# A two-layer graph kernel: 33 of 60 listing rounds of the hub rows placed among the bit unpackings, and an earlier place for the sums of y

## The chip, the cores and the metric

The kernel runs on one core of one Trainium2 chip. The metric is the device time of one execution in microseconds. Five engines work side by side, each through its own queue in order: TensorE (PE in the profile; PEld is its weight load), VectorE (DVE), ScalarE (ACT), GpSimd (POOL) and SyncE (SP, which issues DMAs). Waits are written by hand with semaphores.

## The reference

Inputs are `x` (8192 x 128), a 0/1 matrix `adj` (8192 x 8192) with ones on the diagonal, and the weights. Node i has many neighbours when i is small: the first 128 rows, the hub rows, have by far the most.

```
h = relu(layernorm(x));  H = h @ W.T + b
att = softmax over the neighbours of leaky_relu(A*s + A*r.T)      # layer 0
x1 = x + att @ H
h = relu(layernorm(x1)); y = h @ weight                           # layer 1
p = max(adj @ y + bias, 0)
out[i] = x1[i] + max over the neighbours j of i of p[j]
```

## The kernel before, in words

`adj` is read once, a tile of 128 rows at a time. TensorE packs eight columns into a word, VectorE takes the non-zero words out with MAX8 and MATCH_REPLACE8 and makes lists of neighbours. Rows are sorted by degree within four groups and written as records; 63 ranked tiles of 128 rows then gather their neighbours' rows of `h_table` with indirect DMAs of POOL into `ring`, and attention, layernorm and the product with `weight` give y, which is scattered to `y_table`. In this stage `trec` (12 records of 256 floats per partition) holds the rows' own records. The rows of the first 28 tiles are also kept as packed words in `packed`.

**The dense stage and the sums of y (lines 1571 to 1653).** For the first 28 tiles, adj @ y is a dense product: 7 batches of 4 tiles, 8 blocks of 128 x 8 columns each, so 56 steps. In step n VectorE unpacks eight bit planes (`unpack`, L1571, the instructions at L1580) into one of three bit buffers, and TensorE multiplies with y in three bf16 parts, 24 matmuls of 512 columns (L1225). `unpack(n)` waits until TensorE has finished block n - 3 (`s_bitsfree`). For the other 36 ranked tiles POOL gathers the neighbours' rows of y (`gather_y`, L725; 191 gathers at L732), VectorE sums them (`sum_rows`, L1630: the reduction at L1499, then three small operations, L1639 to L1643), and POOL scatters the sums into `p_table` (`scatter_p`, L736; L739). POOL issues gather tile m, then the scatter of tile m - 3; gather tile m waits for sum m - 4 at least. VectorE's loop is written out in one order: in step n the unpacking, then the sums that `sums_behind(n)` names.

```python
return [m for m in range(len(Y_SLOTS)) if min((sum(Y_SLOTS[:m + 1]) + m + 8) * 9 // 32, DENSE_BATCHES * BLOCKS - 1) == step]
```

Behind each batch ACT applies bias and relu (L978), TensorE transposes (L1211), ACT copies (L985) and SP stores four tiles to `p_table` (L580). When all batches and the neutral row are stored, SP sets `s_ptable`. ACT's first bank loads (L997) wait for it, and so does POOL, which also waits for all blocks, for the scatters, and issues an IOTA (L750) in front of it.

**The final stage.** POOL gathers ten lists of overlong rows (L757) and then, tile by tile, the neighbours' rows of p (`gather_p`, L773: 66 tiles, 560 gathers). VectorE takes the maximum over each tile (`best_of`, L1499, L1729), makes one-hot rows (L1778) with which TensorE brings the results back into the order of the nodes (L1246), and between tiles lists the hub rows' neighbours: `hub_round` (L1673) takes 8 neighbours per row out of a chunk of 1024 columns. A chunk's first round multiplies the chunk of `adj` with the column numbers (L1678, waits for its DMA, L585 or L595); each round is a MAX8 (L1681) and, but for a chunk's last, a MATCH_REPLACE8 (L1684). 18 + 8 + 7 + 6 + 6 + 5 + 5 + 5 = 60 rounds, then 48 picks (`hub_pick`). `hub_work` (L244) spreads them over the tiles in front of tile 47, whose three segment tiles gather what was listed. The column numbers come from the IOTA and a conversion on VectorE (L1659).

Of the kernel before, what the change touches and what calls it, by code (L numbers as in the profile page):

```python
# [7 lines left out]
I32, U32, U16 = mybir.dt.int32, mybir.dt.uint32, mybir.dt.uint16  # L8
ALU, ACT, AX = mybir.AluOpType, mybir.ActivationFunctionType, mybir.AxisListType

P = 128
# [3 lines left out]
WORDS = 1024  # L15
PLANES = N // WORDS
BLOCKS = WORDS // P
# [38 lines left out]
DENSE_BATCHES = DENSE // BATCH  # L56
# [5 lines left out]
HUB_ROUNDS = [18, 8, 7, 6, 6, 5, 5, 5]  # L62
HUB_LIST = 8 * sum(HUB_ROUNDS)
HUB_KEEP = 384
GSTEP = 32
BUFS = 4
CHUNKS = 4
# [62 lines left out]
Y_SLOTS = A_SLOTS[DENSE_FROM:]  # L130
# [106 lines left out]

def sums_behind(step):

    return [m for m in range(len(Y_SLOTS)) if min((sum(Y_SLOTS[:m + 1]) + m + 8) * 9 // 32, DENSE_BATCHES * BLOCKS - 1) == step]  # L240

def hub_work(n):  # L244

    rounds = sum(HUB_ROUNDS)
    work = [2] * rounds + [1] * (HUB_KEEP // 8)
    ready = [sum(work) * min(sum(C_SLOTS[1:m + 2]) / sum(C_SLOTS[1:HUB_AT - 10]), 1) for m in (n - 1, n)]
    return [r for r in range(len(work)) if (n == 0 or sum(work[:r + 1]) > ready[0]) and sum(work[:r + 1]) <= ready[1]]

def build(nc, x, adj, W0, b0, a_s, a_r, W1, b1, out):
    ctx = ExitStack()
    with ctx:
# [6 lines left out]
        def sem(name):  # L260
# [13 lines left out]
        a_buf = sb("a_buf", [P, 2, N])  # L274
# [7 lines left out]
        hub_in = [wbuf[:, i * WORDS:(i + 1) * WORDS] for i in range(2)]  # L282
        rec_all = [sb(f"rec_all{i}", [P, max(n * (LISTS + LIST + w) for _, n, w in GROUPS[i::2])]) for i in range(2)]
        rec = [rec_all[g % 2][:, 0:n * (LISTS + LIST + w)].rearrange("p (n c) -> p n c", n=n)
               for g, (_, n, w) in enumerate(GROUPS)]
# [3 lines left out]
        trec = sb("trec", [P, RECORDS, LISTS])  # L289
# [12 lines left out]
            "p (u d) -> p u d", d=D) for j in range(2)] for i in range(2))  # L302
        hub_max = a_buf[:, 1, 0:HUB_CLASSES[0][2] * D].rearrange("p (s d) -> p s d", d=D)
        hub_out = a_buf[:, 1, HUB_CLASSES[0][2] * D:(HUB_CLASSES[0][2] + 1) * D]
        hub_iota_i = a_buf[:, 1, 2 * WORDS:3 * WORDS].bitcast(I32)
        hub_iota = a_buf[:, 1, 3 * WORDS:4 * WORDS]
        hub_list = a_buf[:, 1, 4 * WORDS:4 * WORDS + HUB_LIST]
        hub_keep = a_buf[:, 1, 5 * WORDS:5 * WORDS + HUB_KEEP]
        hub_slots = a_buf[:, 1, 6 * WORDS:6 * WORDS + HUB_KEEP].bitcast(U32)
        dense_acc = a_buf[:, 0, :].rearrange("p (t d) -> p t d", d=D)  # L310
        dense_x1 = xs
# [55 lines left out]
        V = sb("V", [P, WORDS])  # L367
# [39 lines left out]
        hub_over = sb("hub_over", [P, PLANES])  # L407
# [55 lines left out]
        s_own, s_bits, s_bitsfree, s_relu, s_ptr, s_prow = (  # L463
            sem(n) for n in ("s_own", "s_bits", "s_bitsfree", "s_relu", "s_ptr", "s_prow"))
        s_pst = [sem(f"s_pst{i}") for i in range(2)]
        s_hubin = [sem(f"s_hubin{i}") for i in range(2)]
        s_iota, s_chunk, s_slots, s_segst, s_segin = (sem(n) for n in ("s_iota", "s_chunk", "s_slots", "s_segst",
                                                                       "s_segin"))
# [21 lines left out]
        def _(sp):  # L490
# [59 lines left out]
            def load_words(c):  # L550
                sp.dma_start(words_in[c % 2], packed[c * BATCH:(c + 1) * BATCH, :, :].rearrange(
                    "u p n -> p u n")).then_inc(s_wordsin[c % 2], 16)
# [22 lines left out]
            for c in range(DENSE_BATCHES):  # L575
                if c + 2 < DENSE_BATCHES:
                    sp.wait_ge(s_bits, (c + 1) * BLOCKS)
                    load_words(c + 2)
                sp.wait_ge(s_prow, c + 1)
                sp.dma_start(p_table[c * BATCH * P + 1:(c + 1) * BATCH * P + 1, :].rearrange(  # L580
                    "(u p) d -> p u d", p=P), hT[c % 2][:]).then_inc(s_pst[c % 2], 16)
            sp.dma_start(p_table[0:1, :], lowest_row[:]).then_inc(s_lowst, 16)
            sp.wait_ge(s_bitsfree, DENSE_BATCHES * BLOCKS)
            for c in range(2):
                sp.dma_start(hub_in[c], adj[0:P, c * WORDS:(c + 1) * WORDS]).then_inc(s_hubin[c], 16)  # L585
            for i in range(2):
                sp.wait_ge(s_pst[i], 16 * len(range(i, DENSE_BATCHES, 2)))
            sp.wait_ge(s_lowst, 16)
# [1 line left out]
            sp.wait_ge(s_overmax, 2)  # L590
            for g in range(len(GROUPS)):
                sp.dma_start(over_top[:, g, :], over_max[g * TOP:(g + 1) * TOP, :]).then_inc(s_overtop, 16)
            for c in range(2, PLANES):
                sp.wait_ge(s_chunk, c - 1)
                sp.dma_start(hub_in[c % 2], adj[0:P, c * WORDS:(c + 1) * WORDS]).then_inc(s_hubin[c % 2], 16)  # L595

            sp.wait_ge(s_slots, 1)
# [57 lines left out]
        def _(pool):  # L655
# [3 lines left out]
            for m in (ident[:], w0_rhs[:, 0:D]):  # L659
                pool.affine_select(out=m, in_=m, compare_op=ALU.not_equal, fill=1.0, base=0,  # L660
                                   pattern=[[-1, P]], channel_multiplier=1).then_inc(s_c1, 1)
# [8 lines left out]
                               pattern=[[1, P]], channel_multiplier=-1).then_inc(s_c1, 1)  # L670
# [65 lines left out]
            def scatter_p(m):  # L736
                g, i, _ = RANKED[DENSE_FROM + m]
                pool.wait_ge(s_ysum, m + 1)
                pool.indirect_dma_start(p_table, bass.IndirectOffsetOnAxis(srec_u[g][:, i, ROW1:ROW1 + 1], 0),  # L739
                                        y_save[:, m, :], None).then_inc(s_pscat, 16)  # L740

            for m in range(len(Y_SLOTS)):
                gather_y(m)
                if m >= 3:
                    scatter_p(m - 3)
            for m in range(len(Y_SLOTS) - 3, len(Y_SLOTS)):
                scatter_p(m)

            pool.wait_ge(s_bitsfree, DENSE_BATCHES * BLOCKS)
            pool.iota(hub_iota_i, pattern=[[1, WORDS]], base=0, channel_multiplier=0).then_inc(s_iota, 1)  # L750
            pool.wait_ge(s_ptable, 1)
            pool.wait_ge(s_doubled, 2)
            pool.wait_ge(s_pscat, 16 * len(Y_SLOTS))
# [529 lines left out]
        def _(dve):  # L1283
            own_steps = itertools.count(1)
# [345 lines left out]
            def sum_rows(m):  # L1630
                k, at = Y_SLOTS[m], Y_AT[m]
                g, i, _ = RANKED[DENSE_FROM + m]
                row = squares[:]
                dve.wait_ge(s_rows[m % BUFS], Y_COUNT[m])
                if m > 0:
                    dve.wait_ge(s_ysum, m)
                over_slots(row, at, k, ALU.add).then_inc(s_own, 1)
                dve.wait_ge(s_own, next(own_steps))
                dve.scalar_tensor_tensor(row, y_save[:, m, :], srec[g][:, i, OWN:OWN + 1], row, ALU.mult, ALU.add).then_inc(s_own, 1)  # L1639
                dve.wait_ge(s_own, next(own_steps))  # L1640
                dve.tensor_tensor(row, row, b1_rep[:], ALU.add).then_inc(s_own, 1)
                dve.wait_ge(s_own, next(own_steps))
                dve.tensor_scalar(y_save[:, m, :], row, 0.0, None, ALU.max).then_inc(s_ysum, 1)  # L1643

            dve.wait_ge(s_b1, 32)
            for n in range(DENSE_BATCHES * BLOCKS):
                if n >= len(FIRST_BITS):
                    unpack(n)
                for s in LATER_SPLITS.get(n, ()):
                    split_y(s)  # L1650
                for m in sums_behind(n):
                    sum_rows(m)
            for g in range(2, NG):
                lists = srec_u[g][:, :, LIST:]
                dve.tensor_scalar(lists, lists, 0.5, None, ALU.mult)
            dve.drain().then_inc(s_doubled, 1)
            dve.wait_ge(s_bitsfree, DENSE_BATCHES * BLOCKS)
            dve.wait_ge(s_iota, 1)
            dve.tensor_copy(hub_iota, hub_iota_i)  # L1659
            for g, (a, n, _) in enumerate(GROUPS):  # L1660
                for j in range(GROUP_HOTS[g]):
                    at = hot_column(g, 0, j)
# [6 lines left out]
            dve.drain()  # L1669
            dve.tensor_scalar(none_col[:, 1:T], none_col[:, 1:T], 0.5, LOWEST, ALU.is_lt, ALU.mult)  # L1670
            dve.drain()

            def hub_round(n):  # L1673
                c = [i for i in range(PLANES) if sum(HUB_ROUNDS[:i]) <= n][-1]
                r = n - sum(HUB_ROUNDS[:c])
                if r == 0:
                    dve.wait_ge(s_hubin[c % 2], 16 * (c // 2 + 1))
                    dve.scalar_tensor_tensor(V[:], hub_iota, float(c * WORDS + 1), hub_in[c % 2], ALU.add, ALU.mult).then_inc(s_chunk, 1)  # L1678
                    dve.wait_ge(s_chunk, c + 1)
                best = hub_list[:, 8 * n:8 * n + 8]  # L1680
                dve.max(best, V[:]).then_inc(s_own, 1)  # L1681
                dve.wait_ge(s_own, next(own_steps))
                if r < HUB_ROUNDS[c] - 1:
                    dve.match_replace(V[:], best, V[:], 0.0).then_inc(s_own, 1)  # L1684
                    dve.wait_ge(s_own, next(own_steps))
                else:
                    dve.tensor_scalar(hub_over[:, c:c + 1], best[:, 7:8], 0.0, None, ALU.is_gt)

            def hub_pick(n):
                best = hub_keep[:, 8 * n:8 * n + 8]  # L1690
                dve.max(best, hub_list).then_inc(s_own, 1)
                dve.wait_ge(s_own, next(own_steps))
                if n < HUB_KEEP // 8 - 1:
                    dve.match_replace(hub_list, best, hub_list, 0.0).then_inc(s_own, 1)  # L1694
                    dve.wait_ge(s_own, next(own_steps))
                else:
                    dve.tensor_copy(hub_slots, hub_keep)
                    dve.tensor_scalar(hub_list[:, 0:HUB_KEEP], hub_keep, 0.0, 0.0, ALU.is_gt, ALU.add,
                                      accum_out=hub_step[:, 0:1]).then_inc(s_own, 1)
# [87 lines left out]
            rounds = sum(HUB_ROUNDS)  # L1787
# [74 lines left out]
```

## Time and profile before

| what | value |
|---|---|
| median of 3 runs | 2263.07 us (2261.94 to 2264.63) |
| the profiled execution | 2259.59 us, span 2257.8 us |
| mean granted clock of TensorE | 0.768 |
| VectorE busy | 1498.2 us (66%) |
| POOL busy | 1422.3 us (63%) |
| TensorE busy (matmul) | 1240.6 us (55%) |
| chain that ended last, by engine | POOL 36%, PE 19%, issue 15%, DMA 13%, DVE 9% |

The span runs from the first to the last instruction; the execution's own time is 1.8 us longer. The chain is followed back from the last instruction to whatever released each step. The dense stage lies from about 1180 to 1480 us, the final stage from about 1503 us to the end.

### The profile page before, as it was taken

The page shows a single profiled execution, that of the slowest core. Times are in us where ns is not written, and L with a number is a line of the kernel's source. Part 1 is how long each engine was busy: PE and PEld are TensorE (multiplying, and loading weights), DVE is VectorE, ACT ScalarE, POOL GpSimd, SP SyncE. Part 2 cuts the span into 40 slices and gives each one's busy share as a digit, 9 for nine tenths or more (in the row PEclk, how much of TensorE's full clock was granted, in tenths as well). Part 3 has the DMA queues.
Part 4 walks back from the last instruction along what each step waited for, and adds up shares of the span by engine and source line. Part 5 has one row for each costly group of instructions (what it writes and reads, how often), then busy time and mean ns, then how long its engine had stood idle before and what let it go on. Part 6 is the DMA issues. An engine that isn't in the chain of part 4 may idle for free.

```text
span 2257.8 us, 18555 instructions
## 1 busy us (share of the span) xinstructions
PE 1240.6 (55%) x5026; PEld 654.1 (29%) x5093; DVE 1498.2 (66%) x3498; ACT 464.0 (21%) x1561; POOL 1422.3 (63%) x1465
## 2 busy tenths in 40 slices
PE   3675426663555646642559999923651223683057
PEld 1442114431343313332544444411220101231023
DVE  6988888998655655436358555636795878972154
ACT  0552125531233414551550000000000000000000
POOL 0010377754577757668747756677777777777774
PEclk8888767877877777765779999966775556896578
DMA  9999968989996899942443222142122321211232
GB/s 345 409 379 396 413 190 318 365 343 336 377 392 244 315 391 391 398 172 59 117 146 107 80 83 69 54 92 60 52 69 62 98 79 52 80 52 53 63 94 61
DMA packets 165882, 443.40 MB, mean 196 GB/s; under 512 B 32658, under 2 KB 95941, under 8 KB 132878
## 3 DMA queue, kind: packets, MB, share of 16 engines
q1 hardware_dynamic: 83102, 307.91, 35.8%
q0 software_dynamic: 49360, 108.63, 17.2%
q10 hardware_dynamic: 33312, 25.63, 3.7%
q8 instruction: 43, 0.70, 0.1%
q14 instruction: 65, 0.53, 0.1%
HBM read 404.00 MB, written 37.98 MB: 196 GB/s over the span
## 4 chain that ended last, share of the span: by engine, by line
POOL 36%; PE 19%; issue 15%; DMA 13%; DVE 9%; ACT 3%; SPq 3%; DVEq 0%; ACTq 0%; POOLq 0%
POOL ring L699 12%; PE psV L1225 11%; POOL rec_all L773 11%; POOL ring L773 9%; DMA a_buf<-in_adj 8%; PE psV L1052 3%; SPq L494 2%; POOL records L685 2%; DMA ring<-h_table,srec 1%; DMA srec<-records 1%; PE psH L1108 1%; ACT hn L796 1%; DVE squares L1499 1%; DVE a_buf L1694 1%; PE psH L1090 1%
## 5 line engine op out<-in xcount | busy, mean ns | idle before, releaser
L699 POOL DMA_INDIRECT ring<-h_table,srec x505 | 495.7, 982 | 214.0 <-issue 151.8
L1052 PE MATMUL psV<-a_buf,bit_ident 128*128 128x512 bf16 x1024 | 321.6, 480 | 202.4 <-DMA a_buf<-in_adj 173.6
L773 POOL DMA_INDIRECT rec_all<-p_table,srec x325 | 322.8, 993 | 99.0 <-issue 96.3
L1246 PE MATMUL psV<-a_buf,trec 128*128 128x512 f32 (+1 forms) x398 | 232.3, 735 | 219.9 <-DVE trec L1729 102.9
L1052 PEld LDWEIGHTS psV<-a_buf,bit_ident 128*128 128x128 bf16 x1024 | 115.7, 116 | 391.0 <-issue 281.2
L732 POOL DMA_INDIRECT ring<-y_table,srec x191 | 185.3, 970 | 60.8 <-issue 58.4
L1246 PEld LDWEIGHTS psV<-a_buf,trec 128*128 128x128 f32 x398 | 92.0, 241 | 358.5 <-issue 160.4
L1225 PE MATMUL psV<-rec_all,a_buf 128*128 128x512 bf16 x869 | 194.1, 379 | 1.0
L1108 PE MATMUL psH<-ring,ident 128*128 128x128 f32 x1010 | 152.2, 314 | 71.0 <-DVE trec L1494 37.3
L773 POOL DMA_INDIRECT ring<-p_table,srec x154 | 149.5, 970 | 46.9 <-issue 46.6
L1246 PE MATMUL psH<-a_buf,trec 128*128 128x512 f32 x124 | 79.4, 774 | 167.4 <-DVE trec L1499 126.7
L1108 PEld LDWEIGHTS psH<-ring,ident 128*128 128x128 f32 x1010 | 146.5, 228 | 81.6 <-issue 67.7
L1484 DVE SCALAR_TENSOR_TENSOR e_sc<-e_sc 128x6 f32<-128x6 f32 (+18 forms) x63 | 10.5, 167 | 179.1 <-ACT e_sc L849 178.7
L865 ACT ACTIVATE ring<-ring,prob 128x128 f32<-128x128 f32 x423 | 128.5, 388 | 1.5
L1017 ACT ACTIVATE hn<-psV 128x512 f32<-128x512 f32 (+1 forms) x12 | 6.9, 588 | 555.2 <-PE psV L1246 413.8
L1225 PEld LDWEIGHTS psV<-rec_all,a_buf 128*128 128x128 bf16 x888 | 86.9, 98 | 103.9
L674 POOL DMA_DIRECT2D h_table<-stage x16 | 12.3, 766 | 162.1 <-ACT rs_col L814 162.1
L1580 DVE TENSOR_SCALAR rec_all<-a_buf 128x512 uint16<-128x512 uint16 x296 | 69.3, 304 | 66.9 <-PE psV L1225 66.9
L1225 PE MATMUL psV<-wbuf,a_buf 128*128 128x512 bf16 x447 | 104.1, 388 | 4.7 <-DVE wbuf L1580 3.1
L1499 DVE TENSOR_REDUCE trec<-ring 128x128 f32<-128x3456 f32 (+7 forms) x9 | 40.5, 4504 | 99.4 <-DMA ring<-p_table,w_aug 58.1
L685 POOL DMA_INDIRECT records<-rec_all,rank x63 | 60.9, 967 | 70.0 <-DVE rank L1472 51.4
L709 POOL DMA_INDIRECT y_table<-trec,srec x63 | 63.7, 1011 | 59.3 <-ACT trec L901 40.6
(258 smaller groups left out, 2418.2 us busy)
## 6 DMA issues: line engine op xcount, KB each, us to landing
a_buf<-in_adj SPq DMA_DIRECT2D x256, 1024.0 KB
ring<-h_table,srec POOLq DMA_INDIRECT x505
trec<-records ACTq DMA_DIRECT2D x63, 128.0 KB, 3.9
packed<-wbuf ACTq DMA_DIRECT2D x28, 256.0 KB, 7.4
a_buf<-packed SPq DMA_DIRECT2D x7, 1024.0 KB, 5.5
rec_all<-p_table,srec POOLq DMA_INDIRECT x325
h_table<-stage POOLq DMA_DIRECT2D x16, 258.0 KB, 7.6
a_buf<-r_row SPq DMA_DIRECT2D x1, 4096.0 KB, 18.6
```

The costliest lines, as they stand in the source:

```text
L685: pool.indirect_dma_start(records[g], bass.IndirectOffsetOnAxis(rank[:, g, i:i + 1], 0), rec[g][:, i, :], None).then_inc(s_rec, 16)
L699: pool.indirect_dma_start(ring[:, A_AT[q] + j, :], None, h_table, bass.IndirectOffsetOnAxis(srec_u[g][:, i, LIST + j:LIST + j + 1], 0)).th ...
L709: pool.indirect_dma_start(y_table, bass.IndirectOffsetOnAxis(srec_u[g][:, i, ROW1:ROW1 + 1], 0), trec[:, q % RECORDS, :], None).then_inc(s ...
L732: pool.indirect_dma_start(ring[:, Y_AT[m] + j, 0:D], None, y_table.rearrange("n (two d) -> (n two) d", two=2), bass.IndirectOffsetOnAxis(s ...
L773: pool.indirect_dma_start(ring[:, at + j, 0:D] if at < RING else side[:, at - RING + j, :], None, p_table, bass.IndirectOffsetOnAxis(slot, ...
L865: act.activation(row, row, ACT.Copy, scale=prob[q % 2][:, j:j + 1])
L1052: last = pe.matmul(psV[n % 2][:, h * BANK:(h + 1) * BANK].rearrange("p (g n) -> p g n", n=P), bit_ident[:, k, :], rows[:, :, k, :], start= ...
L1108: pe.matmul(psH[q % 2][:, 0:D], ident[:], ring[:, A_AT[q] + j, 0:D], start=(j == 0), stop=False)
L1225: last = pe.matmul(psA[c % 2], y_part[part][:, at:at + D], bit_rows[(c * BLOCKS + i) % 3][:, k, :], start=(i == 0 and k == 0 and part == 0 ...
L1246: pe.matmul(psO[b % len(psO)][:, 0:width], results[:, n % RESULTS, :], hot[:, c % HOT, at:at + width], start=(ranked_tile(n) == FIRST[g]), ...
L1499: return dve.tensor_reduce(to, rows.rearrange("p s d -> p d s"), AX.X, op)
L1580: last = dve.tensor_scalar(bit_rows[n % 3][:, k, :].bitcast(U16).rearrange("p (u n) -> p u n", n=P), words_in[c % 2][:, :, b * P:(b + 1) * ...
```

## The change

Three chunks of the listing (18 + 8 + 7 = 33 rounds) go into VectorE's loop of the dense stage: round r stands in step 10 + r * 46 // 33, behind that step's unpacking and sums. Their chunks of `adj`, the column numbers and the list lie in `trec`, which the attention no longer uses there. SP loads the three chunks in batches 0, 1 and 4. The IOTA is issued behind gather tile 1, the conversion stands in step 6. `sums_behind` divides by 5 instead of multiplying by 9/32. The other 27 rounds and the picks stay in the final stage.

```diff
+EARLY_CHUNKS = 3
+EARLY_LOAD = [0, 1, 4]
+EARLY_ROUNDS = sum(HUB_ROUNDS[:EARLY_CHUNKS])
...
 def sums_behind(step):
-    return [m for m in range(len(Y_SLOTS)) if min((sum(Y_SLOTS[:m + 1]) + m + 8) * 9 // 32, DENSE_BATCHES * BLOCKS - 1) == step]
+    return [m for m in range(len(Y_SLOTS)) if min((sum(Y_SLOTS[:m + 1]) + m + 8) // 5, DENSE_BATCHES * BLOCKS - 1) == step]
+def early_rounds(step):
+    return [r for r in range(EARLY_ROUNDS) if 10 + r * (DENSE_BATCHES * BLOCKS - 10) // EARLY_ROUNDS == step]
 def hub_work(n):
-    rounds = sum(HUB_ROUNDS)
+    rounds = sum(HUB_ROUNDS) - EARLY_ROUNDS
...
-    return [r for r in range(len(work)) if ...]
+    return [EARLY_ROUNDS + r for r in range(len(work)) if ...]
...
+        t_flat = trec[:].rearrange("p r c -> p (r c)")
+        early_in = t_flat[:, 0:WORDS]
+        hub_iota_i = early_in.bitcast(I32)
+        hub_iota = t_flat[:, WORDS:2 * WORDS]
+        hub_list = t_flat[:, 2 * WORDS:2 * WORDS + HUB_LIST]
+        hub_keep = t_flat[:, 2 * WORDS + HUB_LIST:2 * WORDS + HUB_LIST + HUB_KEEP]
...
                     load_words(c + 2)
+                for h in range(EARLY_CHUNKS):
+                    if c == EARLY_LOAD[h]:
+                        sp.wait_ge(s_chunk, h + 1)
+                        sp.dma_start(early_in, adj[0:P, h * WORDS:(h + 1) * WORDS]).then_inc(s_hubin[h % 2], 16)
                 sp.wait_ge(s_prow, c + 1)
...
-            for c in range(2):
-                sp.dma_start(hub_in[c], adj[0:P, c * WORDS:(c + 1) * WORDS]).then_inc(s_hubin[c], 16)
+            for c in range(EARLY_CHUNKS, EARLY_CHUNKS + 2):
+                sp.dma_start(hub_in[c % 2], adj[0:P, c * WORDS:(c + 1) * WORDS]).then_inc(s_hubin[c % 2], 16)
...
                     scatter_p(m - 3)
+                if m == 1:
+                    pool.iota(hub_iota_i, pattern=[[1, WORDS]], base=0, channel_multiplier=0).then_inc(s_iota, 1)
...
             pool.wait_ge(s_bitsfree, DENSE_BATCHES * BLOCKS)
-            pool.iota(hub_iota_i, pattern=[[1, WORDS]], base=0, channel_multiplier=0).then_inc(s_iota, 1)
...
                 for m in sums_behind(n):
                     sum_rows(m)
+                if n == 6:
+                    dve.wait_ge(s_iota, 1)
+                    dve.tensor_copy(hub_iota, hub_iota_i).then_inc(s_chunk, 1)
+                for r in early_rounds(n):
+                    hub_round(r)
```

`hub_round` itself moves in front of this loop; it reads `early_in` for a chunk below 3 and counts `s_chunk` one higher, for the conversion.

## Rows read from the trace of the kernel before

**Rows 1.** Busy time by stretch: us, PE, PEld, DVE, ACT, POOL busy (x), PEclk, DMA, GB/s.

```profile
1200.00:1480.00 280.00, 277.64 (x1270) 127.63 (x1296) 175.90 (x560) 7.73 (x13) 193.26 (x199) 0.99 0.26 74
1480.00:1503.20 23.20, 0.66 (x4) 0.42 (x4) 8.37 (x29) 1.26 (x2) 17.04 (x18) 0.59 0.51 152
...
1515.88:2235.40 719.52, 303.70 (x551) 124.59 (x552) 475.92 (x660) 7.06 (x12) 549.17 (x560) 0.69 0.24 67
```

**Rows 2.** Waits from 1510 us to the end: waiter <- releaser: us, times, longest.

```profile
POOL rec_all L773 <- DVE trec L1729: 2.4, 8, 0.3
```

**Rows 3.** The chain that ended last, 1458 to 1506: start us, us, what.

```profile
1458.78 0.44 PE psT L1211 x4
1459.22 5.19 PE psV L1225 x24
...
1494.77 3.51 DMA ring<-y_table,srec
...
1503.20 1.12 POOL a_buf L757
```

**Rows 4.** Timeline of ACT behind the last block: start, us, what [idle before].

```profile
1479.97 0.69 ACT L978 ACTIVATE hn<-psV,b_col 128x512 f32<-128x512 f32 x1 [20.12 <-PE psV L1225]
...
1484.46 0.42 ACTq L997 DMA_DIRECT2D a_buf<-y_table  x1
```

**Rows 5.** Waits, 1160 to 1560 us.

```profile
DVE rec_all L1580 <- PE psV L1225: 66.9, 30, 3.7
...
POOL p_table L739 <- DVE rec_all L1643: 29.9, 12, 5.3
DVE wbuf L1580 <- PE psV L1225: 29.6, 16, 3.4
```

**Rows 6.** Timelines of DVE and POOL around a chunk's first round.

```profile
1538.68 1.20 DVE L1678 SCALAR_TENSOR_TENSOR V<-a_buf,wbuf 128x1024 f32<-128x1024 f32 x1
1539.92 1.23 DVE L1681 MAX8 a_buf<-V 128x8 f32<-128x1024 f32 x1
...
1542.51 1.23 DVE L1681 MAX8 a_buf<-V 128x8 f32<-128x1024 f32 x1
...
1538.62 2.09 POOL L773 DMA_INDIRECT rec_all<-p_table,srec  x1 [0.30 <-issue]
1541.02 0.94 POOL L773 DMA_INDIRECT rec_all<-p_table,srec  x1 [0.30 <-issue]
```

**Rows 7.** Timelines of POOL and DVE, 1494 to 1503.

```profile
1501.06 0.99 POOL L750 IOTA a_buf<- 128x1024 int32 x1
...
1498.30 0.42 DVE L1499 TENSOR_REDUCE squares<-ring 128x128 f32<-128x256 f32 x1 [2.27 <-DMA ring<-y_table,srec]
...
1499.47 0.23 DVE L1643 TENSOR_SCALAR rec_all<-squares 128x128 f32<-128x128 f32 x1
```

**Rows 8.** The loads of chunks of adj at L595.

```profile
DMA to landing us min/median/max: 3.4/3.4/3.5
```

**Rows 9.** Timeline of DVE: unpackings without a sum between, and two sums.

```profile
1391.04 1.87 DVE L1580 TENSOR_SCALAR rec_all<-a_buf 128x512 uint16<-128x512 uint16 x8 [3.26 <-PE psV L1225]
1396.22 1.82 DVE L1580 TENSOR_SCALAR wbuf<-a_buf 128x512 uint16<-128x512 uint16 x8 [3.31 <-PE psV L1225]
...
1466.10 1.25 DVE L1499 TENSOR_REDUCE squares<-ring 128x128 f32<-128x640 f32 x1
...
1468.42 1.03 DVE L1499 TENSOR_REDUCE squares<-ring 128x128 f32<-128x512 f32 x1
```

**Rows 10.** POOL by stretch, two stretches without a wait: us, busy (x), PEclk, DMA, GB/s.

```profile
1184.17:1304.78 120.61, 91.97 (x94) 0.99 0.34 99
1368.33:1448.50 80.17, 61.10 (x63) 1.00 0.29 71
```

**Rows 11.** PE by stretch, around its one idle time in the dense stage.

```profile
1197.80:1200.93 3.13, 0.00 (x1) 1.00 0.55 133
1200.93:1207.80 6.87, 6.87 (x25) 0.75 0.54 127
```

More of the change, by code:

```diff
@@ L238, in sums_behind @@
 def sums_behind(step):
-    return [m for m in range(len(Y_SLOTS)) if min((sum(Y_SLOTS[:m + 1]) + m + 8) * 9 // 32, DENSE_BATCHES * BLOCKS - 1) == step]
+    return [m for m in range(len(Y_SLOTS)) if min((sum(Y_SLOTS[:m + 1]) + m + 8) // 5, DENSE_BATCHES * BLOCKS - 1) == step]
+def early_rounds(step):
+    return [r for r in range(EARLY_ROUNDS) if 10 + r * (DENSE_BATCHES * BLOCKS - 10) // EARLY_ROUNDS == step]
 def hub_work(n):
-    rounds = sum(HUB_ROUNDS)
+    rounds = sum(HUB_ROUNDS) - EARLY_ROUNDS
     work = [2] * rounds + [1] * (HUB_KEEP // 8)
     ready = [sum(work) * min(sum(C_SLOTS[1:m + 2]) / sum(C_SLOTS[1:HUB_AT - 10]), 1) for m in (n - 1, n)]
-    return [r for r in range(len(work)) if (n == 0 or sum(work[:r + 1]) > ready[0]) and sum(work[:r + 1]) <= ready[1]]
+    return [EARLY_ROUNDS + r for r in range(len(work)) if (n == 0 or sum(work[:r + 1]) > ready[0]) and sum(work[:r + 1]) <= ready[1]]
 def build(nc, x, adj, W0, b0, a_s, a_r, W1, b1, out):
@@ L304, in build @@
         hub_out = a_buf[:, 1, HUB_CLASSES[0][2] * D:(HUB_CLASSES[0][2] + 1) * D]
[L305 to L308, printed above, removed]
+        t_flat = trec[:].rearrange("p r c -> p (r c)")
[4 more added lines that the diff above has]
+        hub_keep = t_flat[:, 2 * WORDS + HUB_LIST:2 * WORDS + HUB_LIST + HUB_KEEP]
         hub_slots = a_buf[:, 1, 6 * WORDS:6 * WORDS + HUB_KEEP].bitcast(U32)
@@ L592, in _ @@
                 sp.dma_start(over_top[:, g, :], over_max[g * TOP:(g + 1) * TOP, :]).then_inc(s_overtop, 16)
-            for c in range(2, PLANES):
-                sp.wait_ge(s_chunk, c - 1)
+            for c in range(EARLY_CHUNKS + 2, PLANES):
+                sp.wait_ge(s_chunk, c)
                 sp.dma_start(hub_in[c % 2], adj[0:P, c * WORDS:(c + 1) * WORDS]).then_inc(s_hubin[c % 2], 16)
@@ L1643, in sum_rows, with hub_round @@
                 dve.tensor_scalar(y_save[:, m, :], row, 0.0, None, ALU.max).then_inc(s_ysum, 1)
+            def hub_round(n):
+                c = [i for i in range(PLANES) if sum(HUB_ROUNDS[:i]) <= n][-1]
+                r = n - sum(HUB_ROUNDS[:c])
+                if r == 0:
+                    dve.wait_ge(s_hubin[c % 2], 16 * (c // 2 + 1))
+                    dve.scalar_tensor_tensor(V[:], hub_iota, float(c * WORDS + 1),
+                                             early_in if c < EARLY_CHUNKS else hub_in[c % 2], ALU.add, ALU.mult).then_inc(s_chunk, 1)
+                    dve.wait_ge(s_chunk, c + 2)
+                best = hub_list[:, 8 * n:8 * n + 8]
+                dve.max(best, V[:]).then_inc(s_own, 1)
+                dve.wait_ge(s_own, next(own_steps))
+                if r < HUB_ROUNDS[c] - 1:
+                    dve.match_replace(V[:], best, V[:], 0.0).then_inc(s_own, 1)
+                    dve.wait_ge(s_own, next(own_steps))
+                else:
+                    dve.tensor_scalar(hub_over[:, c:c + 1], best[:, 7:8], 0.0, None, ALU.is_gt)
             dve.wait_ge(s_b1, 32)
@@ L1657, in _ @@
             dve.wait_ge(s_bitsfree, DENSE_BATCHES * BLOCKS)
-            dve.wait_ge(s_iota, 1)
-            dve.tensor_copy(hub_iota, hub_iota_i)
             for g, (a, n, _) in enumerate(GROUPS):
@@ L1671, in _ @@
             dve.drain()
[L1673 to L1687, printed above, removed]
             def hub_pick(n):
```

## Prediction

> **What bounds the kernel now.** I read the views from the coarse to the fine: busy time by stretch, the waits, the chain, then the timelines of single engines.
>
> The busy time by stretch [rows 1] splits what the change touches in three. From 1200 to 1480 us TensorE is busy 277.6 of 280: the dense product (L1225), which VectorE feeds with unpacked bits. From 1480 to 1503.2 TensorE does nothing and VectorE 8.4 us; only POOL works. From 1515.9 to 2235.4 POOL holds 560 gathers in 719.5 us, one each 1.285 us, while VectorE is busy 476 of 719 and TensorE 304. The waits of that last stretch [rows 2] show POOL idle for nothing but its own issue, plus 2.4 us behind VectorE. So the final stage is a queue of gathers on POOL, and how busy VectorE is beside it costs nothing. The end stands a fixed time behind the moment when POOL may begin it, which is the first of the ten gathers of L757, at 1503.20.
>
> What lets it begin? The chain [rows 3] runs through TensorE to 1464.4, then leaves it for VectorE's sums and the last y gathers on POOL, the scatters of their sums, and L757. TensorE's product was finished at 1479.97, and ACT's bank loads, which wait for the same mark as L757 (s_ptable), are issued at 1484.46 [rows 4]. So the y gathers make the start 1503.2 - 1484.5 = 18.7 us later than TensorE would. They are late since POOL waited 29.9 us for sums that VectorE does late (L739 behind L1643) [rows 5]. In the same stretch VectorE waited 66.9 + 29.6 = 96.5 us for TensorE to free a bit buffer. This is the slack in which the change puts work.
>
> **The change, part by part.** *Rounds out of the final stage.* A round is 1.23 us of MAX8 and then a MATCH_REPLACE8, 2.59 us from one MAX8 to the next; a chunk's first also has the multiplication of L1678, 1.24 us from its start to the MAX8 [rows 6]. 33 rounds, three of them without a replacement (2.59 - 1.23 = 1.36 less), and three chunk starts are 33 x 2.59 - 3 x 1.36 + 3 x 1.24 = 85.1 us of VectorE. The final stage gives them back for nothing, as POOL is its bound. One thing POOL may get: the gather beside the first chunk start took 2.09 us where the next took 0.94 [rows 6]. Three such starts move to a stretch where, by the sum below, POOL sets the end too, so at most 3 x 1.15 = 3.4 us change places. I count zero, and keep 3.4 us on both sides for the range.
>
> *Iota and conversion.* The IOTA (0.99 us [rows 7]) leaves POOL's queue behind the last scatter and goes in among the gathers, in front of gather tile 2: 1.3 us with the 0.30 between two instructions of POOL [rows 6]. The conversion goes into step 6, behind which VectorE still waits for rows, so the end does not see it.
>
> *Early loads.* Three DMAs of 512 KB on SP, in front of the p_table stores. Behind SP's waits on s_chunk stand only those stores and the next word loads. The first goes out behind the conversion of step 6, and a load of this kind lands within 3.5 us [rows 8]; its round comes in step 10, four unpackings and a sum later, some 10 us. Cost nothing; if the cover went, 3.5 us once.
>
> *Sums of y.* This is the term that decides. A step is one unpacking and one block of 24 matmuls, 5.18 us at TensorE's pace: VectorE's unpackings that wait for TensorE start at 1391.04 and 1396.22 [rows 9]. The old rule put 32/9 = 3.6 POOL operations into a step, the new one 5. POOL did 94 operations in its first 120.6 us and 63 in the 80.2 us in which it waited for nobody [rows 10], 1.283 and 1.273 us each; I take 1.28. In 5.18 us it does four, and five take 6.4 us. So the new rule asks for rows before they are there. VectorE's queue is in order: a sum that waits for its rows holds the unpacking behind it, and TensorE, at most three bit buffers behind, starves. Besides, from step 10 on an average step has an unpacking of 1.85 us, 0.9 sums of about 2.3 us (the two sums that start at 1466.10 and 1468.42 [rows 9]) and 0.7 rounds of 2.6 us: 5.8 us, more than 5.18 without any wait. Both say that the slack of 96.5 us does not hold.
>
> **The sum** follows from the last sum. By the rule (191 + 35 + 8) // 5 = 46, it stands in step 46, and the unpackings 47 to 55 stand behind it.
> - POOL starts at 1184.17 [rows 10]. Until the last gather it has 190 gathers and 32 scatters ahead of it: 222 x 1.28 = 284.2, and 1.3 for the iota: the last gather starts at 1469.7.
> - In the trace the last gather's sum starts 3.53 us behind it (1494.77, 1498.30), and a sum of two rows takes 1.4 [rows 3, 7]: done at 1474.6.
> - Step 46 also holds round 26, a chunk's first: 1538.68 to 1542.51, 3.83 us [rows 6]: 1478.4. Unpacking 47: 1.85 us [rows 9]: 1480.3.
> - Now nine blocks are left to TensorE, 9 x 5.18 = 46.6, with one group of transposes of 0.44 [rows 3]: 1527.4. VectorE's steps 47 to 55, with 1.85 us and at most a round, keep ahead.
> - Step 46 takes 6.4 us of gathers and 3.8 of the round, block 46 only 5.18, so TensorE idles some 5 us before block 47. In the trace an idle time of 3.13 us was followed by 24 matmuls that took 6.87 us until the next group, instead of 5.18, at a mean granted clock of 0.75, so half of the time at the lower level (1.2 of 2.4 GHz) [rows 11]; over the whole stretch behind 1200 the pace is that of the full level [rows 1, 9]. That adds 1.7: 1529.1.
> - Relu, transposes, store and mark take 4.5 us, 1479.97 to 1484.46 [rows 4]: L757 can begin at 1533.6 instead of 1503.2, **30.4 us later**. The y scatters end about 1479 and no longer matter.
>
> Everything behind moves by that. The profiled execution took 2259.6 us (span 2257.8), 3.5 us under the median of the runs; set on the median, 2263.1 + 30.4 = **2293.5 us**.
>
> *The clock in the steps before 47.* TensorE has a gap in most of these steps, and a fall like the one of [rows 11] may follow some. Where a step is 6.4 us by POOL, a block of 6.87 instead of 5.18 mostly fills the gap behind it, so the falls before 47 are hidden and the sum keeps its 1.7. If none were hidden, 36 steps (11 to 46) would pay 1.7 each: +61 us, the second rival. The Trainium skill ("TensorE: Matmul & The Clock Gate", section "HAM oscillation — how this bites in real kernels") speaks for that rival: it says that idle gaps of TensorE that come back with each tile make its clock fall each time, so that the price is paid per gap and not once; by it alone the time would be some 2354 us.
>
> *Bounds.* Pace of POOL: at its bare 1.25 us (0.94 and 0.30 idle [rows 6]) the sum falls by 6.7. Clock: 0 to 3.4. Chunk starts: -3.4 to +3.4. A late load: 3.5. Together +20 to +38, which is 2283 to 2302.
>
> **Rivals.**
> 1. *Faster: the slack holds.* VectorE's rounds fill only its waits, TensorE ends at 1480, the gathers are no longer held and end about 1475, and L757 starts at 1484.6: -18.6 us, 2244.5. For it: 96.5 us of waits against 85.1 of rounds, and a chain that goes through held gathers. Against: it needs every sum's rows to be there when its step comes, so five operations in 5.18 us, a pace under 1.04 us each; POOL was at 1.28 in 157 operations. Chance 0.06.
> 2. *Much slower: the clock's falls are paid.* Either at each gap, +61 us, 2354; or the nine blocks from 47 on run at the lower level, twice 5.18 us each: +46.6, less the 1.7 counted, 2338. Against the first: POOL's pace sets the steps, and a slower block fits into them. Against the second: in the trace the lower level held for half of a block's time while TensorE had work [rows 11], and nothing stops TensorE in these nine. Chance 0.03.
> 3. *No change.* TensorE ends near 1498 and the two effects cancel: L757 near 1503, 2263. It needs the last sums to be some 30 us earlier than POOL's pace allows, or the nine blocks to be only three. Chance 0.04.
> 4. *The rounds were the cost.* If VectorE's load in the final stage did hold POOL, taking 85 us away would shorten it; the waits there allow 2.4 us at most [rows 2]. It is inside the range.
>
> **How the numbers follow.** The forecast with its bounds has 0.87. It rests on a queue in order and on counts, the durations are all in the trace, and so it takes most of the chance. What a measurement of this kernel can tell from no change is about 0.2%, 4.5 us. Faster: rival 1, 0.06. Same: rival 3, 0.04. Slower: 0.87 + 0.03 = 0.90. The range of the forecast alone, 2283 to 2302, leaves out little more than the rivals; I keep it.
>
> **What the profile after would show.** Right: L1225 with gaps of some us in front of many blocks between 1250 and 1480, waiting for L1580; VectorE's sums (L1499) waiting 30 us or more for the y gathers; POOL's waits for sums near zero, its last y gather near 1470; TensorE busy without a gap for the last nine blocks and done near 1529; L757 near 1533; from there to the end the same 755 us as now. Wrong: TensorE still done at 1480 (rival 1), the granted clock at one half over the last blocks (rival 2), or a final stage whose length changes by more than 4 us, which would say that POOL was not its only bound.

## The result, and the profile after

The changed kernel took 2295.06 us (median of 7 runs, 2292.81 to 2300.66), the kernel before 2261.72 us (8 runs, 2257.99 to 2264.63): 1.0151 times as long, 95% interval 1.0137 to 1.0166. It is slower by 33 us; the forecast was 2293.5, in a range of 2283 to 2302.

Its lines are moved: L1240 is the dense matmul (L1225 before), L1595 the unpacking (L1580), L1514 the reductions (L1499), L746 and L753 the y gathers and the scatters of sums (L732, L739), L772 the overlong gathers (L757), L1665, L1669 and L1672 a round's three instructions, L1012 ACT's first bank load (L997).

The profiled execution has a span of 2285.9 us. First the waits from 1160 to 1590 us (us in total, times, longest):

```profile
POOL a_buf L772 <- SPq L603: 58.4, 1, 58.4
...
DVE squares L1514 <- DMA ring<-y_table,srec: 41.6, 16, 7.1
...
PE psV L1240 <- DVE rec_all L1595: 21.5, 9, 5.4
...
PE psV L1240 <- DVE wbuf L1595: 15.5, 6, 4.5
...
DVE rec_all L1595 <- PE psV L1240: 6.9, 3, 3.4
...
DVE wbuf L1595 <- PE psV L1240: 1.6, 2, 1.1
...
POOL p_table L753 <- DVE rec_all L1658: 1.3, 4, 0.4
...
POOL ring L746 <- DVE rec_all L1658: 0.3, 1, 0.3
```

Set against [rows 5], the waits have changed sides. VectorE hardly waits for TensorE (96.5 us before, 6.9 + 1.6 = 8.5 now); TensorE waits 21.5 + 15.5 = 37 us for VectorE's unpackings (3.1 before). POOL hardly waits for sums (29.9 us at its scatters before, 1.3 now); VectorE waits 41.6 us for POOL's gathers (15.9 before). And where the final stage began as soon as the last scatter had landed, POOL now stands idle for 58.4 us until SP's mark says that the dense product is stored.

Next the timeline of VectorE in step 46 and at the start of step 47:

```profile
1471.53 0.42 DVE L1514 TENSOR_REDUCE squares<-ring 128x128 f32<-128x256 f32 x1 [3.52 <-DMA ring<-y_table,srec]
...
1472.84 1.22 DVE L1665 SCALAR_TENSOR_TENSOR V<-trec 128x1024 f32<-128x1024 f32 x1
1474.10 1.23 DVE L1669 MAX8 trec<-V 128x8 f32<-128x1024 f32 x1
1475.36 0.09 DVE L1672 MATCH_VALUE_LOAD V<-trec,V 128x8 f32 x1
1475.44 1.21 DVE L1672 MATCH_REPLACE8 V<-trec,V 128x1024 f32<-128x1024 f32 x1
1476.68 1.70 DVE L1595 TENSOR_SCALAR rec_all<-a_buf 128x512 uint16<-128x512 uint16 x8
```

This is the queue in order: the last sum waits 3.52 us for its rows, then come the sum, round 26 with its chunk start, and only then unpacking 47. On TensorE's timeline the same moment looks like this:

```profile
1467.70 5.34 PE L1240 MATMUL psV<-rec_all,a_buf 128*128 128x512 bf16 x24
1478.44 1.03 PE L1240 MATMUL psV<-rec_all,a_buf 128*128 128x512 bf16 x2 [5.40 <-DVE rec_all L1595]
1479.70 6.40 PE L1240 MATMUL psV<-rec_all,a_buf 128*128 128x512 bf16 x21 [0.22 <-issue]
1485.93 5.34 PE L1240 MATMUL psV<-wbuf,a_buf 128*128 128x512 bf16 x24
```

5.40 us idle, then block 47, and behind it eight more at full pitch until 1528. The end of the stage, in the timelines of ACT and of POOL (the pair that answers to [rows 3, 4]):

```profile
1528.01 0.69 ACT L993 ACTIVATE hn<-psV,b_col 128x512 f32<-128x512 f32 x1 [20.12 <-PE psV L1240]
...
1532.48 0.42 ACTq L1012 DMA_DIRECT2D a_buf<-y_table  x1
```

```profile
1468.02 0.94 POOL L746 DMA_INDIRECT ring<-y_table,srec  x1 [0.30 <-issue]
...
1473.20 1.69 POOL L753 DMA_INDIRECT p_table<-rec_all,srec  x1 [0.40 <-DVE rec_all L1658]
1533.26 0.97 POOL L772 DMA_INDIRECT a_buf<-p_table,words  x1 [58.36 <-SPq L603]
```

On the clocks of the two executions the last y gather is 26.8 us earlier than before (1494.77), and the first overlong gather 30.1 us later (1503.20). But the first y gather began at 1184.17 in the one and at 1180.59 in the other; counted from it, the last y gather is 23.2 us earlier and the first overlong gather 33.7 us later. What POOL won with its gathers, the nine blocks behind the last sum took, and more. Busy time by stretch shows both halves (us, PE, PEld, DVE, ACT, POOL busy, PEclk, DMA, GB/s), to be held against [rows 1]:

```profile
1200.00:1480.00 280.00, 242.84 (x1045) 106.69 (x1065) 232.35 (x588) 6.42 (x10) 210.40 (x213) 0.94 0.28 82
...
1545.91:2263.50 717.59, 304.78 (x552) 125.10 (x553) 394.21 (x561) 7.06 (x12) 547.24 (x560) 0.69 0.24 65
```

In the dense stage TensorE falls from 277.6 to 242.8 us of 280 and VectorE rises from 175.9 to 232.4. In the final stage VectorE falls from 476 to 394 us, and the 560 gathers take 717.6 us where they took 719.5: 82 us less of VectorE bought 2 us at most.

### The profile page after: what moved, and what is told of

It reads as the page before. It is cut to its first block, busy times and chain, and to the rows that moved or that the text cites. A ratio compares the mean times of both kernels' runs of the same rounds, so it can differ in the third digit from the quotient of the medians.

```text
span 2285.9 us, 18580 instructions
## 1 busy us (share of the span) xinstructions
PE 1244.6 (54%) x5026; PEld 643.9 (28%) x5093; DVE 1494.4 (65%) x3498; ACT 463.7 (20%) x1561; POOL 1423.4 (62%) x1465
## 4 chain that ended last, share of the span: by engine, by line
POOL 52%; issue 20%; DMA 10%; PE 7%; DVE 5%; ACT 2%; SPq 2%; DVEq 0%; POOLq 0%; ACTq 0%
POOL ring L713 17%; POOL rec_all L788 14%; POOL ring L788 9%; POOL ring L746 7%; DMA a_buf<-in_adj 5%; POOL records L699 3%; PE psV L1240 2%; PE psV L1067 2%; DMA ring<-h_table,srec 2%; SPq L504 2%; POOL y_table L723 1%; DMA srec<-records 1%; POOL p_table L753 1%; PE psH L1123 1%; DMA rec_all<-p_table,srec 1%
## 5 line engine op out<-in xcount | busy, mean ns | idle before, releaser
L746 POOL DMA_INDIRECT ring<-y_table,srec x191 | 187.4, 981 | 60.4 <-issue 60.1
L1240 PE MATMUL psV<-rec_all,a_buf 128*128 128x512 bf16 x869 | 203.1, 390 | 22.9 <-DVE rec_all L1595 21.5
L1123 PE MATMUL psH<-ring,ident 128*128 128x128 f32 x1010 | 146.9, 307 | 72.0 <-DVE trec L1509 37.8
L1123 PEld LDWEIGHTS psH<-ring,ident 128*128 128x128 f32 x1010 | 141.7, 221 | 81.9 <-issue 67.7
L1499 DVE SCALAR_TENSOR_TENSOR e_sc<-e_sc 128x6 f32<-128x6 f32 (+18 forms) x63 | 10.6, 168 | 179.5 <-ACT e_sc L864 179.2
L1240 PEld LDWEIGHTS psV<-rec_all,a_buf 128*128 128x128 bf16 x888 | 87.9, 100 | 134.4 <-issue 21.5
L1514 DVE TENSOR_REDUCE trec<-ring 128x128 f32<-128x3456 f32 (+7 forms) x9 | 40.5, 4503 | 127.3 <-DMA ring<-p_table,srec 69.2
L1240 PE MATMUL psV<-wbuf,a_buf 128*128 128x512 bf16 x447 | 110.7, 406 | 17.1 <-DVE wbuf L1595 15.5
L1514 DVE TENSOR_REDUCE trec<-rec_all 128x128 f32<-128x1152 f32 (+13 forms) x21 | 46.8, 2228 | 109.9 <-DMA rec_all<-p_table,srec 83.4
L723 POOL DMA_INDIRECT y_table<-trec,srec x63 | 64.6, 1026 | 60.4 <-ACT trec L916 39.6
```

Of the source, the lines that this page charges most:

```text
L723: pool.indirect_dma_start(y_table, bass.IndirectOffsetOnAxis(srec_u[g][:, i, ROW1:ROW1 + 1], 0), trec[:, q % RECORDS, :], None).then_inc(s ...
L746: pool.indirect_dma_start(ring[:, Y_AT[m] + j, 0:D], None, y_table.rearrange("n (two d) -> (n two) d", two=2), bass.IndirectOffsetOnAxis(s ...
L1123: pe.matmul(psH[q % 2][:, 0:D], ident[:], ring[:, A_AT[q] + j, 0:D], start=(j == 0), stop=False)
L1240: last = pe.matmul(psA[c % 2], y_part[part][:, at:at + D], bit_rows[(c * BLOCKS + i) % 3][:, k, :], start=(i == 0 and k == 0 and part == 0 ...
L1514: return dve.tensor_reduce(to, rows.rearrange("p s d -> p d s"), AX.X, op)
```

## The experiments

Two theories were set against each other. Theory A is the forecast's: the *place of the sums* decides, as a sum that waits for POOL holds the unpackings behind it, and each block behind the last sum costs its 5.18 us after it. Theory B, the forecast's second argument (5.8 us of VectorE in a step): *VectorE's load* decides, the 85 us of rounds starve TensorE wherever the sums stand.

The moment of the first y gather differs between executions, from 1180.6 to 1194.0 us, with nothing in front of it changed, and the ends move with it. So beside the times stands the stretch from the first y gather to the first overlong gather, and from there to the end, from each profile:

| kernel | time to before (95%) | first y to first overlong gather, us | from there to the end, us |
|---|---|---|---|
| before | 1 | 319.0 | 754.6 |
| the change | 1.0151 (1.0137 to 1.0166) | 352.7 | 752.6 |
| rounds_alone | 0.9995 (0.9986 to 1.0005) | 319.5 | 754.8 |
| sums_alone | 1.0125 (1.0108 to 1.0141) | 344.5 | 753.9 |
| six_a_step | 1.0267 (1.0248 to 1.0286) | 385.2 | 755.2 |
| four_a_step | 0.9919 (0.9907 to 0.9931) | 301.3 | 753.7 |
| four_sums_alone | 0.9913 (0.9900 to 0.9927) | 299.8 | 754.4 |
| double_max | 1.0000 (0.9990 to 1.0009) | 318.9 | 752.0 |

The last column stays between 752.0 and 755.2 in all of them. All that the edits did happened in the middle one.

**The rounds without the new place of the sums** (rounds_alone):

```diff
 # the changed kernel, sums_behind; the rest of the line is left out
-(sum(Y_SLOTS[:m + 1]) + m + 8) // 5
+(sum(Y_SLOTS[:m + 1]) + m + 8) * 9 // 32
```

> The change with the old place of the sums (9/32), so the 33 rounds, the early loads, the IOTA and the conversion alone. Theory A (the place of the sums): the last sums stand in step 55 again and behind them no block, the y gathers end near 1500 us, the first overlong gather starts within 3 us of 1503, so the time is that of before, 2258 to 2264 us. Theory B (VectorE's load): 85 us of rounds starve TensorE whatever the sums do; TensorE has gaps in the dense stage and the time is 2280 us or more.

Measured 2265.36 against 2266.28 us of before in the same runs: no difference, as theory A had it (both a few us above the first set of runs, and above the 2258 to 2264 expected, so the ratio counts; in the profile the y gathers began 4.3 us later than in that of before, and the stretch is the same within 0.5 us). Its waits, 1160 to 1600 us:

```profile
POOL p_table L753 <- DVE rec_all L1658: 25.7, 11, 5.1
...
DVE rec_all L1595 <- PE psV L1240: 10.4, 11, 1.9
...
DVE wbuf L1595 <- PE psV L1240: 3.8, 3, 2.4
...
PE psV L1240 <- DVE wbuf L1595: 2.6, 2, 2.1
...
PE psV L1240 <- DVE rec_all L1595: 1.5, 1, 1.5
```

This is slack being used: VectorE's waits for TensorE fall from 96.5 to 14.2 us, and TensorE still hardly waits (4.1 us). Theory B falls: at the old place of the sums 33 rounds do fit among the unpackings. They bring nothing there either.

**The new place of the sums without the rounds** (sums_alone):

```diff
 # the kernel before, sums_behind; the rest of the line is left out
-(sum(Y_SLOTS[:m + 1]) + m + 8) * 9 // 32
+(sum(Y_SLOTS[:m + 1]) + m + 8) // 5
```

> The kernel before with the new place of the sums (5 operations a step), no round moved. Theory A: the last sum still stands in step 46 and is done when POOL's pace allows, near 1473 us; nine blocks behind it, so TensorE ends near 1524 and the time is 24 us above before, 2283 to 2290; 95 us of VectorE's time go into waits for gathers. Theory B: without the rounds VectorE has slack, TensorE ends near 1480, and the time is that of before or up to 18 us less.

Measured 2294.94 against 2266.28 us, 1.0125 or 28 us slower (25.5 by the stretch, 24 expected). The time itself lies above the 2283 to 2290 expected, mostly as before was slower in these runs too. The waits of the same window:

```profile
DVE squares L1499 <- DMA ring<-y_table,srec: 102.4, 32, 11.9
...
PE psV L1225 <- DVE rec_all L1580: 21.0, 9, 4.8
...
PE psV L1225 <- DVE wbuf L1580: 14.2, 8, 4.0
```

With no round in the stage, VectorE waits 32 times for the rows of its 36 sums, 102 us in all, and TensorE waits 35 us for unpackings that stand behind those sums. So the one number 5 makes most of the loss: 25.5 of the change's 33.7 us in the stretch. The other 8.2 are what the rest of the change adds once the queue is held. The last y gather starts 287.4 us behind the first, not 284.1: the IOTA is 1.3 of these 3.3 us, and two gathers that a chunk start stretched are 1.6 (last section). The first overlong gather starts 65.2 us behind the last y gather, not 60.4, of which round 26 in step 46 is 3.8.

**Six operations a step** (six_a_step), the dose of theory A raised:

```diff
# the changed kernel, the same expression
-(sum(Y_SLOTS[:m + 1]) + m + 8) // 5
+(sum(Y_SLOTS[:m + 1]) + m + 8) // 6
```

> The change with six operations a step instead of five. Theory A: the last sum is done at the same moment (POOL's pace), but in step 39, so 16 blocks stand behind it instead of 9: seven more of 5.18 us, 36 us, less 1 us as no chunk starts in that step: 2325 to 2333. Theory B: VectorE's work is the same, the time stays at that of the change, 2290 to 2300.

Measured 2328.28 us (2325.06 to 2332.68), 1.0267 of before. VectorE's work is the same as in the change, and the loss is almost twice as large. The last sum, in step 39, and the round and unpacking behind it:

```profile
1477.53 0.42 DVE L1514 TENSOR_REDUCE squares<-ring 128x128 f32<-128x256 f32 x1 [1.68 <-DMA ring<-y_table,srec]
...
1478.84 1.22 DVE L1669 MAX8 trec<-V 128x8 f32<-128x1024 f32 x1
...
1481.42 1.70 DVE L1595 TENSOR_SCALAR rec_all<-a_buf 128x512 uint16<-128x512 uint16 x8
```

and TensorE's blocks 40 and 41, the first two behind it:

```profile
1483.27 10.52 PE L1240 MATMUL psV<-rec_all,a_buf 128*128 128x512 bf16 x48 [0.29 <-DVE rec_all L1595]
```

The sum starts 290.2 us behind the first y gather (1187.3), in the change 290.9 (1180.59 to 1471.53): POOL's pace sets it in both. Behind it stand 16 blocks instead of 9, and the stretch grows by 32.5 us against the change. I expected 35: the account had left out that TensorE hardly idled before the last run of blocks this time (0.29 us instead of 5.40), so the 2.3 us that the clock cost at block 47 of the change did not recur. In the times the step is 26 us by the ratios; the two were measured against before on different occasions, and why the step is smaller there was not settled.

**Four operations a step** (four_a_step), the pace that POOL has. The offset goes from 8 to 12, which puts each sum one step later:

```diff
# the changed kernel, the same expression
-(sum(Y_SLOTS[:m + 1]) + m + 8) // 5
+(sum(Y_SLOTS[:m + 1]) + m + 12) // 4
```

> The change with four operations a step, (sum + m + 12) // 4, the rounds still among the unpackings. Theory A: a step of 5.18 us holds four POOL operations of 1.28, so the sums find their rows, TensorE has no gap of more than 2 us behind step 8 and ends near 1480, the y gathers end near 1480 too, the first overlong gather starts at 1484 to 1488: 15 to 19 us under before, 2242 to 2247. Theory B: the rounds still starve TensorE, 2275 or more.

Measured 2249.77 against 2266.28 us: 16.5 us faster by these medians, 18 by the ratio of 0.9919 and 17.8 by the stretch, where 15 to 19 were expected. The time itself is above the 2242 to 2247 expected, again as before was slower in these runs. The waits:

```profile
DVE wbuf L1595 <- PE psV L1240: 4.6, 3, 2.4
DVE squares L1514 <- DMA ring<-y_table,srec: 4.0, 2, 3.3
POOL a_buf L772 <- SPq L603: 3.4, 1, 3.4
POOL p_table L753 <- DVE rec_all L1658: 3.3, 3, 2.1
```

Between POOL, VectorE and TensorE no line waits more than 5 us in the whole stage. The y gathers and the dense product end within 5 us of each other (last y gather at 1484.95, the last block done at 1489.40), and the final stage starts 301.3 us behind the first gather.

**Four a step without the rounds** (four_sums_alone): the same formula in the kernel before.

> The kernel before with the sums at four operations a step, (sum + m + 12) // 4, and no round moved. Theory A (the place of the sums sets when the final stage begins, and the rounds are free on either side): from the first y gather to the first overlong gather 301 us as with the rounds moved, the time 0.9915 to 0.9935 of before, equal to four_a_step within 3 us. Rival (the rounds out of the final stage are worth something): four_a_step is faster than this one by more than 4 us, so this ratio is 0.995 or more.

Measured 2246.37 against 2265.27 us, 0.9913 (0.9915 to 0.9935 expected), and 0.9919 with the rounds moved: the same within the intervals, and 1.4 us apart by the stretch. With four operations a step the rounds are free in the dense stage, and their absence is worth nothing in the final stage. Both versions beat both kernels of this case; this one is the smaller edit.

**Every MAX8 twice** (double_max), VectorE's load in the final stage raised:

```diff
 # the kernel before, hub_round
+dve.max(best, V[:]).then_inc(s_own, 1)
+dve.wait_ge(s_own, next(own_steps))
 dve.max(best, V[:]).then_inc(s_own, 1)
 dve.wait_ge(s_own, next(own_steps))
```

> The kernel before with every MAX8 of the listing's 60 rounds issued twice: 75 us more of VectorE in the final stage, the result of each round the same. If POOL's queue of gathers alone sets that stage, the time stays within 3 us of before (ratio 0.9985 to 1.0015) and POOL's waits for VectorE stay under 6 us. If VectorE's load counts there, up to 75 us slower, 1.005 or more.

Measured 1.0000 (0.9990 to 1.0009). Its stretch of the final stage by busy time, and POOL's only wait for VectorE in it:

```profile
1515.88:2235.40 719.52, 301.42 (x548) 124.19 (x549) 547.11 (x717) 7.06 (x12) 548.25 (x563) 0.68 0.27 67
```

```profile
POOL rec_all L773 <- DVE trec L1731: 2.1, 7, 0.3
```

VectorE is busy 547 us of this window instead of 476, and nothing behind it is later. POOL's queue alone sets the stage.

## Why the prediction was right, point by point

- *The final stage is POOL's queue, and 85 us less of VectorE are worth nothing there.* Shown from both sides: rounds out (rounds_alone, 0.9995) and load doubled (double_max, 1.0000).
- *Five operations a step are more than POOL's pace.* Shown by sums_alone, and by four_a_step, where four find their rows.
- *The last sum in step 46, nine blocks behind it.* Shown by six_a_step. The terms of the sum, forecast and measured: last y gather behind the first 285.5 and 287.4 us; its sum begun 3.53 and 3.51 us later; sum 1.4 and 1.3; round 26 3.83 and 3.84; unpacking 1.85 and 1.76 (1476.68 to TensorE's 1478.44); nine blocks with transposes and the clock 48.8 and 49.6 (1478.44 to 1528.01); to the first overlong gather 4.5 and 5.25. Together 349.4 and 352.7.
- *Mis-sized terms.* Two stand out. POOL needed 1.289 us an operation, not 1.28: each of two chunk starts on VectorE stretched the gather beside it (last section), where the forecast had counted zero in the sum and kept the term for the range. And for the start of L757 I had read ACT's bank load, which waits for the same mark; POOL was 0.78 us later (1532.48, 1533.26). Of the 3.3 us by which the profiled stretch exceeded the sum these two make 2.7. The nine blocks add 0.8, mostly the clock (2.3 us for the 1.7 forecast). The forecast's bounds are also added up wrongly: by its own terms they give +18.6 to +39.0 us, not +20 to +38.
- *The slack does not hold, since a step averages 5.8 us of VectorE.* This half of the argument was weak, though its number was near: between unpackings 11 and 47 of the changed kernel (1240.71 to 1476.68) VectorE was busy 193.25 of 235.97 us, 5.4 us a step. With the sums at the old place the rounds did fit (TensorE waited 4.1 us), and without any round the new place lost 25.5 us. It is the waits for rows that used most of the slack up; what else was changed, the rounds above all, added 8.2 of 33.7 us. What the load would cost with five operations a step and all rows in time, no run shows.
- *The clock.* TensorE's clock fell behind several idle times, and the falls ahead of block 47 were hidden, as forecast: POOL, which set the moment of the last sum, waited for sums 1.6 us in all. But the idle times were fewer than forecast: TensorE waited in front of 12 of the 36 blocks 11 to 46, not of most, so the second rival's price of 36 falls was too high as well. The lines are in the last section.
- *The rivals.* Rival 1 (2244.5 us, the slack holds) is the time that four_a_step reaches by its ratio: its mechanism was sound but for the number of operations a step, which is what the forecast had held against it. Rival 3 needed the effects to cancel, and they did not.

## What to carry to other kernels

Before work is put into an engine's idle time, look at what its queue holds there in order: a wait for a slower producer takes the slack, and everything behind that wait, however short, is late by what the buffers do not cover (102 us of such waits in sums_alone left TensorE waiting 35). Place a consumer's steps by the producer's measured pace (here 1.28 us an operation against a step of 5.18 us, so four and not five), and count what still stands behind the last of them. And ask first whether the stage that is relieved is bound by the engine that is relieved; doubling its load there answers that in one run.

## What the hardware showed that was not expected

A chunk's multiplication on VectorE (SCALAR_TENSOR_TENSOR, two float32 operands in SBUF, 1.22 us) stretches POOL's indirect DMA beside it, and MAX8 and MATCH_REPLACE8 do not (in the kernel before, gathers beside nothing but these two took 0.94 to 0.95 us). In the changed kernel, timelines of VectorE and of POOL:

```profile
1401.44 1.22 DVE L1665 SCALAR_TENSOR_TENSOR V<-trec 128x1024 f32<-128x1024 f32 x1
1402.70 1.23 DVE L1669 MAX8 trec<-V 128x8 f32<-128x1024 f32 x1
```

```profile
1400.42 0.94 POOL L746 DMA_INDIRECT ring<-y_table,srec  x1 [0.30 <-issue]
1401.67 1.81 POOL L746 DMA_INDIRECT ring<-y_table,srec  x1 [0.30 <-issue]
1403.79 0.94 POOL L746 DMA_INDIRECT ring<-y_table,srec  x1 [0.30 <-issue]
```

1.81 us instead of 0.94; at the chunk start of step 10 it was 1.70, and the scatter at 1473.20 took 1.69. At all 16 chunk starts of the two profiles, before and after, the DMA that was running when the multiplication ended came to its own end 0.81 to 0.83 us later. The Trainium skill ("SBUF — State Buffer", section "SBUF: two separate sides") describes one port pair to SBUF that VectorE and GpSimd share by an exclusive lock; VectorE takes it for a whole operation in a 2-port perf mode, or with two SBUF inputs against a GpSimd operation that reads SBUF. It says there that GpSimd, locked out of this pair, cannot write the descriptors of its DMAs. The trace agrees in that the DMA is held until the multiplication ends; that this lock is what holds it, no run here shows.

In the final stage such stretching is small. POOL is busy 549.17 us there [rows 1], and 560 gathers of 0.94 us would be 526.4, so all of it is some 23 us, 0.04 of the 1.285 us a gather. The eight chunk starts of the kernel before stretched their gathers by 4.9 us in all, the first three by 2.1, which is about what the final stage gained (719.5 against 717.6 us). The one-hot rows (L1778) stretch gathers too, to 1.47 us at most.

The clock: two idle times of TensorE in the changed kernel, and the block behind each.

```profile
1371.62 5.34 PE L1240 MATMUL psV<-rec_all,a_buf 128*128 128x512 bf16 x24
1378.77 5.34 PE L1240 MATMUL psV<-rec_all,a_buf 128*128 128x512 bf16 x23 [1.81 <-DVE rec_all L1595]
1388.63 8.18 PE L1240 MATMUL psV<-wbuf,a_buf 128*128 128x512 bf16 x24 [4.52 <-DVE wbuf L1595]
```

By stretch (us, busy, PEclk, DMA, GB/s), the block behind 4.52 us of idling and block 47 behind 5.40, and the eight after it:

```profile
1388.63:1396.64 8.01, 8.01 (x24) 0.64 0.18 49
1478.44:1485.93 7.49, 7.27 (x23) 0.69 0.01 2
```

```profile
1485.93:1528.01 42.08, 41.83 (x193) 1.00 0.02 7
```

The granted clock was 0.64 and 0.69 over these blocks, so partly at the lower level (1.2 GHz), and they took 8.01 and 7.49 us, not 5.18: these two falls lengthened their blocks by 2.8 and 2.3 us, more than the 1.7 of [rows 11]. The Trainium skill ("TensorE: Matmul & The Clock Gate", section "HAM oscillation — how this bites in real kernels") says that recurring gaps are paid each time; the trace agrees that the clock falls again and again. But of these falls only the one at block 47 was paid: up to there POOL set the pace, and a slower block took up a wait that would have come anyway.
